# Attention and expert routing: one product for values and row sums, slots from two scans, normalised rows on ScalarE

## The diff under test

Values: the pad holds ones in the lanes beside each head's values, so one product gives the values in 16 lanes and the row sum in the other 16. ScalarE copies the bank, VectorE picks the other head's lanes over the copy, and a shuffle brings the reciprocal to the lanes of the values. Normalised rows: ScalarE makes xn (from the third batch on) and z as x*scale + shift, and Pool makes the shift, -mean*scale. Slots: two scans, joined by one addition, with one product fewer between them; the slot is split into a tile and a place in the tile, so that the one-hot matrix has 128 columns and not 320. The transposes of the first expert's rows follow each gather.

```diff
+            negated = [0]
+            def scale_of(mv, rs, have_mv, added, have_rs, count, shift, have_shift):
                 wait(pool, have_mv, count)
                 nc.gpsimd.tensor_tensor(rs[:], mv[:, :, 1], eps[:], ALU.add).then_inc(added, 1)
+                nc.gpsimd.tensor_tensor(neg_mean[:], mv[:, :, 0], minus_one[:], ALU.mult).then_inc(s_neg, 1)
...
                 nc.gpsimd.tensor_tensor(rs[:], rs[:], minus_half[:], ALU.pow).then_inc(have_rs, 1)
+                pool.wait_ge(s_neg, negated[0])
+                wait(pool, have_rs, count)
+                nc.gpsimd.tensor_tensor(shift[:], neg_mean[:], rs[:], ALU.mult).then_inc(have_shift, 1)
...
                 for j in range(J):
+                    if j == J - 1 and g == 0 and exists(b - 1):
+                        copy_values(b - 1, 1)
                     act.wait_ge(p_t, J * (G * b + g) + j + 1)
...
+            def copy_values(b, g):
+                act.wait_ge(p_pv, G * b + g + 1)
+                wait(act, e_o, G * (b - 1) + g + 1)
+                nc.scalar.copy(pv_sums[:, g].rearrange("p c s -> p (c s)"), pv_bank(b, g)[:]).then_inc(e_pv, 1)
...
+            def z_normalised(b):
+                act.wait_ge(s_shift2, b + 1)
...
+                for t in range(T):
+                    ins = nc.scalar.activation(z[:, t], x2[:, t], ACT.Identity, scale=rs2[:, t:t + 1],
+                                               bias=shift2[:, t:t + 1])
+                ins.then_inc(e_z, 1)
             for b in STEPS:                                   # ScalarE's order
                 if exists(b):
                     exponential(b, 0)
+                    if exists(b + 2) and b + 2 >= ACT_XN:
+                        rows_normalised(b + 2)
                     exponential(b, 1)
                 if exists(b + 2):
                     ctx_and_quarter(b + 2)
+                if exists(b - 1) and b - 1 != B - 1:
+                    z_normalised(b - 1)
...
+                if exists(b):
+                    copy_values(b, 0)
+                if b == B - 1:
+                    copy_values(b, 1)
...
+            def pick(b, g):
+                bank = pv_bank(b, g)
...
+                V.copy_predicated(pv_sums[:, g, 1], upper_lanes, bank[:, 0:S]).then_inc(s_pick, 1)
+                V.copy_predicated(pv_sums[:, g, 0], upper_lanes, bank[:, S:2 * S]).then_inc(s_pick, 1)
             def normalise(b, g):
-                V.reciprocal(recip_rows[:], bank[:, S:2 * S]).then_inc(s_recip, 1)
+                V.reciprocal(recip_rows[:], pv_sums[:, g, 1]).then_inc(s_recip, 1)
...
+                V.stream_shuffle(recip_own[:], recip_rows[:], mask=[(lane + HD) % RB for lane in range(RB)]).then_inc(s_own, 1)
...
-                V.tensor_tensor(o_t[:, g], bank[:, 0:S], recip_rows[:], ALU.mult).then_inc(e_o, 1)
+                V.tensor_tensor(o_t[:, g], pv_sums[:, g, 0], recip_own[:], ALU.mult).then_inc(e_o, 1)
...
-                    normalise(b - 1, 1)                       # VectorE's order
+                    pick(b - 1, 1)
                 if exists(b + 1):
                     front_q(b + 1)
-                if exists(b + 2):
+                if exists(b - 1):
+                    normalise(b - 1, 1)
+                if exists(b + 2) and b + 2 < ACT_XN:
                     front_xn(b + 2)
...
                 if exists(b):
-                    normalise(b, 0)
+                    pick(b, 0)
                 if exists(b + 1):
                     largest(b + 1, 2)
-                if exists(b - 1):
-                    back_z(b - 1)
...                                                           # behind largest(b + 1, 3) and split_max(b + 1)
+                if exists(b):
+                    normalise(b, 0)
                 if b == B - 1:
+                    pick(b, 1)
                     normalise(b, 1)
...
                 for s in range(2):                            # TensorE, weighted_values
                     for j in range(J):
-                        mm(bank[RB * j:RB * (j + 1), 0:S], v_pad[:, b % 3, H // G * g + 2 * j + s],
-                           probs[0:SK, g, j, s], start=s == 0, stop=s == 1)
-                for s in range(2):
-                    for j in range(J):
-                        ins = mm(bank[RB * j:RB * (j + 1), S:2 * S], ones_pad[:, s],
-                                 probs[0:SK, g, j, s], start=s == 0, stop=s == 1)
+                        ins = mm(bank[RB * j:RB * (j + 1), s * S:(s + 1) * S], v_pad[:, b % 3, H // G * g + 2 * j + s],
+                                 probs[0:SK, g, j, s])
...
+            link(V.tensor_tensor_scan(order_of[:], equal[:], zeros_row[:], stats[:, 5:6], ALU.add, ALU.add), False)
+            link(V.tensor_tensor_scan(rank_above[:], above[:], zeros_row[:], stats[:, 6:7], ALU.add, ALU.add))
...
-            pe.wait_ge(counted, 18)
-            mm(small[:, 0:1], earlier_tile[:], stats_bf[:, 2:3]).then_inc(summed, 1)
-            pe.wait_ge(counted, 19)
-            mm(bank_a[:, P:2 * P], slot_flat[:], to_position[:]).then_inc(slot_pos_ps, 1)
+            mm(bank_a[:, P:2 * P], slot_flat[:], to_position_h[:]).then_inc(slot_pos_ps, 1)
...
-                    for m, (at, rows) in enumerate(SLOTS):
-                        ins = mm(bank_b[0:rows, 6 * m:6 * m + 6], one_hot[:, par, t, at:at + rows],
-                                 token_info[:, t, bass.ds(i, 1)].rearrange("p a c -> p (a c)"),
-                                 start=t == 0 and m == 0, stop=t == NT - 1)
+                    ins = mm(bank_b[:, 0:6 * NM], one_hot[:, par, t],
+                             info_by_tile[:, par, t].rearrange("p m c -> p (m c)"), start=t == 0, stop=t == NT - 1)
...
+            for m, (at, rows) in enumerate(SLOTS):            # TensorE, the first expert's rows
+                pe.wait_ge(gathered[0][m], 16)
+                for k, bank in enumerate((bank_a, bank_b)):
+                    to = bank[:, at:at + rows] if m < NM - 1 else small2[:, k * rows:(k + 1) * rows]
+                    ins = tr(to, xe[0:rows, 0, m, k * P:(k + 1) * P], ident[0:rows, 0:rows])
```

More of the change, by code:

```diff
@@ L89, in xattn_moe @@
         add_rows_of = sb("add_rows_of", [P, H, SK], BF16)
-        ones_pad = sb("ones_pad", [SK, 2, RB])
+        upper = sb("upper", [P, 1], I32)
         expert_of_p = sb("expert_of_p", [P, 2])
@@ L93, in xattn_moe @@
         minus_half = sb("minus_half", [P, 2])
+        minus_one = sb("minus_one", [P, 2])
+        shift1, shift2, neg_mean = (sb(n, [P, T]) for n in ("shift1", "shift2", "neg_mean"))
         eps = sb("eps", [P, 2])
@@ L119, in xattn_moe @@
         recip_rows = sb("recip_rows", [P, S])
+        recip_own = sb("recip_own", [P, S])
         o_t = sb("o_t", [P, G, S])
@@ L176, in xattn_moe @@
         stats_bf = sb("stats_bf", [P, 4], BF16)
-        slot_flat = sb("slot_flat", [P, P])
+        rank_above = sb("rank_above", [P, P])
+        slot_flat = sb("slot_flat", [P, P], F16)
+        to_position_h = sb("to_position_h", [P, P], F16)
         active = sb("active", [P, 8])
@@ L182, in xattn_moe @@
         order_i = sb("order_i", [1, E + 1], I32)
-        slot_of = sb("slot_of", [P, NT, E + 2])
+        slot_of = sb("slot_of", [P, NT, E])
+        place = sb("place", [P, NT, E + 2])
+        tile_edge = sb("tile_edge", [P, NM + 1])
+        reach = sb("reach", [P, NT, E, NM + 1], BF16)
+        in_tile = sb("in_tile", [P, NT, E + 2, NM], BF16)
+        info_by_tile = sb("info_by_tile", [P, 2, NT, NM, 6], BF16)
         gate_rest = sb("gate_rest", [P, 2, NT, E])
-        slot_number = sb("slot_number", [P, CAP], F16)
+        place_number = sb("place_number", [P, P], F16)
         token_info = sb("token_info", [P, NT, E + 2, 6], BF16)
-        one_hot = sb("one_hot", [P, 2, NT, CAP], BF16)
+        one_hot = sb("one_hot", [P, 2, NT, P], BF16)
         spare_row = sb("spare_row", [P, NM])
@@ L201, in xattn_moe @@
         xe = sb("xe", [P, 2, NM, D])
+        pv_sums = xe[:].rearrange("p a m d -> p (a m d)")[:, 0:2 * G * S].rearrange("p (g c s) -> p g c s", g=G, c=2)
         xe_t = sb("xe_t", [P, KD, CAP])
@@ L222, in xattn_moe @@
         st_out = [sem(f"st_out{p}") for p in range(2)]
+        s_neg, s_shift1, s_shift2 = sem("neg_mean_ok"), sem("shift1_ok"), sem("shift2_ok")
         s_unit, s_unit2, s_unit_eps, s_rs3, s_base, s_base_out = (sem(n) for n in (
@@ L235, in xattn_moe @@
             "scores_ps", "max_ok", "max_hi_ok", "max_mid_ok", "addend_ok", "addend_t_ps", "addend_t_ok"))
-        p_t, e_exp, p_pv, s_recip, e_o = (sem(n) for n in (
-            "scores_t_ps", "probs_ok", "pv_ps", "recip_ok", "o_t_ok"))
+        p_t, e_exp, p_pv, e_pv, s_pick, s_recip, s_own, e_o = (sem(n) for n in (
+            "scores_t_ps", "probs_ok", "pv_ps", "pv_copied", "pv_picked", "recip_ok", "recip_moved", "o_t_ok"))
         p_o, e_x2, s_bn2, s_mv2, s_add2, s_rs2, s_x2b, e_z, p_zt, e_zt, p_lg, e_lg = (sem(n) for n in (
@@ L240, in xattn_moe @@
             "z_t_ok", "logits_ps", "logits_ok"))
-        dve_b = sem("dve_b")
```

(155 more changed lines are left out.)

## The computation

```python
# x (8,256,256), ctx (8,77,256), mask (8,256,77); 16 heads of 16; 8 experts, top 2
q, k, v = heads(layernorm(x) @ wq + bq), heads(ctx @ wk + bk), heads(ctx @ wv + bv)
attn = softmax(where(mask == 0, -1e9, q @ k.T / sqrt(16)))
x = x + merge(attn @ v) @ wo + bo
z = layernorm(x)
logits = z.reshape(N, 256) @ Wr + br                 # N = 2048
top_vals, top_idx = top_k(logits, 2); w = softmax(top_vals)
key_mat = where(flat_idx == arange(8)[:, None], w_flat, -1e30)
kv, ki = top_k(key_mat, cap)                         # cap = 320 slots for each expert
y = gelu(z[tok] @ W1 + b1) @ W2 + b2
out = zeros.at[tok].add(y * gate) + z
return x + layer_norm(out, gamma, beta)
```

## Where the time went without the edit

| what | us |
|---|---|
| median of 3 runs (lowest, highest) | 305.24 (305.01, 305.79) |
| the profiled execution: its time, its span | 306.81, 305.0 |
| TensorE busy, share of the span | 232.0, 76% |
| VectorE busy, share of the span | 186.7, 61% |
| ScalarE busy, Pool busy | 67.4, 94.5 |
| a batch, 80.1 to 101.1: TensorE, VectorE, ScalarE busy | 20.17, 14.94, 6.30 of 21.0 |
| last batches, 164 to 200: TensorE, VectorE busy; granted clock | 28.15, 18.38; 0.70 |
| search, 200 to 238: TensorE, VectorE busy; granted clock | 5.55, 34.12; 0.50 |
| one copy of a bank, 128x512, on ScalarE | 0.59 |

### One profiled run, no edit

One profiled execution on the slowest core, in us unless ns is written; L12 is line 12 of the kernel. 1 busy time (PEld: TensorE's weight loads), 2 busy tenths in 40 slices (PEclk: granted clock), 3 DMA queues, 4 the chain that ended last, 5 costly groups with the idle time before them and its releaser, 6 DMA issues.

```text
span 305.0 us, 5239 instructions
## 1 busy us (share of the span) xinstructions
PE 232.0 (76%) x1793; PEld 153.6 (50%) x1793; DVE 186.7 (61%) x650; ACT 67.4 (22%) x143; POOL 94.5 (31%) x150
## 2 busy tenths in 40 slices
PE   1999879999899899899996997421121677999950
PEld 0846446466575666564763665220010565686830
DVE  5385555966965957759457466378899761026162
ACT  2114234043223241340420320000000003442200
POOL 2844010641621424406106115300000047224662
PEclk9999999999999999999997596755555555999995
DMA  7433000130420600400302104120008913201410
GB/s 221 115 107 94 20 2 0 52 113 0 133 63 2 193 2 0 141 0 8 134 0 101 39 3 138 63 75 0 1 1 266 319 42 82 87 18 57 120 43 27
DMA packets 19960, 21.96 MB, mean 72 GB/s; under 512 B 3902, under 2 KB 18492, under 8 KB 19932
## 3 DMA queue, kind: packets, MB, share of 16 engines
q1 hardware_dynamic: 17564, 17.15, 17.7%
q0 software_dynamic: 1136, 3.28, 3.7%
q10 hardware_dynamic: 1232, 1.18, 1.2%
HBM read 11.25 MB, written 10.35 MB: 71 GB/s over the span
## 4 chain that ended last, share of the span: by engine, by line
PE 57%; DVE 24%; issue 6%; POOL 6%; DMA 3%; ACT 2%; SPq 0%; DVEq 0%; POOLq 0%; ACTq 0%
PE bank_a L1157 17%; PE t_ps L1157 14%; PE n_ps L1157 12%; PE bank_b L1157 10%; DVE junk L1021 5%; DVE neg_max L770 2%; DVE k_quads L759 2%; DVE recip_rows L789 2%; POOL out L524 2%; DMA ctx_in<-in_ctx 2%; DVE z L821 1%; PE bank_b L1160 1%; PE bank_a L1160 1%; POOL rs_y L533 1%; DVE candidates L1029 1%
## 5 line engine op out<-in xcount | busy, mean ns | idle before, releaser
L602 ACT ACTIVATE probs<-t_ps 77x512 f32<-77x512 f32 x64 | 32.7, 591 | 48.5 <-PE t_ps L1157 48.5
L789 DVE RECIPROCAL recip_rows<-bank_b 128x256 f32<-128x256 f32 x15 | 26.4, 1757 | 23.4 <-PE bank_b L1157 20.0
L426 POOL TENSOR_TENSOR rs<-mv,eps 128x2 f32<-128x2 f32 x16 | 3.7, 232 | 113.0 <-DVE mv L811 78.5
L770 DVE TENSOR_REDUCE neg_max<-n_ps 128x8 f32<-128x616 f32 x30 | 23.7, 790 | 14.7 <-PE n_ps L1157 14.7
L1157 PE MATMUL n_ps<-k_quads,q_t 64*128 64x308 f32 x120 | 24.1, 479 | 0.5 <-DVE q_t L747 0.5
L501 POOL DMA_INDIRECT xe<-z_table,source_row x6 | 6.4, 1061 | 50.7 <-DVE target_row L1097 49.5
L1157 PE MATMUL t_ps<-xe_t,w_sb 128*128 128x320 f32 x64 | 20.2, 479 | 1.0 <-ACT b_t L673 1.0
L1157 PE MATMUL n_ps<-counts,same_expert 128*128 128x3 bf16 x16 | 3.0, 187 | 22.5 <-DVE junk L1021 22.5
L1157 PE MATMUL t_ps<-q_t,k_quads 32*77 32x256 f32 x256 | 18.6, 406 | 0.0
L1157 PE MATMUL t_ps<-addend_t,add_rows_of 125*77 125x256 bf16 x128 | 17.6, 283 | 0.7 <-ACT addend_t L635 0.5
L1157 PE MATMUL n_ps<-w_sb,probs 128*128 128x256 f32 (+1 forms) x96 | 18.0, 382 | 0.0
(11 more groups left out here) (259 smaller groups left out, 464.4 us busy)
## 6 DMA issues: line engine op xcount, KB each, us to landing
w_sb<-in_L_ffn_W SPq DMA_DIRECT2D x4, 1024.0 KB, 9.3
x_in<-in_x SPq DMA_DIRECT2D x8, 256.0 KB, 2.9
z_table<-z SPq DMA_DIRECT2D x8, 256.0 KB, 2.2
state_table<-z SPq DMA_DIRECT2D x8, 256.0 KB, 2.6
state_table<-x_beta SPq DMA_DIRECT2D x8, 256.0 KB, 2.8
out<-base SPq DMA_DIRECT2D x8, 256.0 KB, 3.0
state_table<-state_rows SPq DMA_DIRECT2D x1, 640.0 KB, 3.2
mask_in<-in_mask_BxSxS_ik SPq DMA_DIRECT2D x8, 77.0 KB, 3.1
```

Source lines behind the costliest of these rows:

```text
L426: nc.gpsimd.tensor_tensor(rs[:], mv[:, :, 1], eps[:], ALU.add).then_inc(added, 1)
L602: nc.scalar.activation(probs[0:SK, g, j].rearrange("k s q -> k (s q)"), t_ps[0:SK, j], ACT.Exp).then_inc(e_exp, 1)
L770: V.tensor_reduce(neg_max[:, t, g], n_banks(b, k)[:, :, 0:J * SK].rearrange("p i (m k) -> p i m k", k=SK), AX.X, ALU.max, negate=True).the ...
L789: V.reciprocal(recip_rows[:], bank[:, S:2 * S]).then_inc(s_recip, 1)
```

## Timing with the edit

New time over old: 1.040, so slower.

The changed kernel takes 321.29 us (median of 4 runs, 316.78 to 324.84) against 305.51 us before: it is slower, ratio 1.040 (95% interval 1.032 to 1.048). The ratio is taken from the two faster of the four runs, because the other two lie over 1.5% above the fastest; the mean granted clock of the four follows their times (0.791 at 324.84, 0.799 at 323.54, 0.815 at 319.04 and 0.819 at 316.78 us).

The account below looks back on a forecast made before the run. TensorE, busy 20.2 of 21.0 us a batch, seemed the limit, then a ring of waits of some 21.1 us; -1 + 0.5 + 3.5 - 4.3 = -1.3, leaning lower, gave 303.5 us, range 298.5 to 308.5.

Parts of the forecast that it names:

- a ring of waits: Chain around one batch, from output product through x2, statistics, Pool, z, copy and picks; forecast to take over at some 21.1 us.
- the 1.9 us a batch saved by halving the products: TensorE, weights times values: sixteen products with the ones pad go, 0.93 us net per half of the heads; not regained.
- +0.5 for the five batches: Five middle batches: with the ring at some 21.1 us, they give +0.5 us together.
- the 0.7 set down: z on ScalarE, one step of the ring between output product and next tile's largest score: about 0.7 us.
- Pool's steps: In the ring, behind x2 and its statistics: Pool's add, negation, power and shift, 1.5 us with the 0.70 us power.
- The terms that were given a time: Ring steps: Pool's 1.5 us, z about 0.7, copy 0.6, two picks about 0.75, reciprocal 1.76, shuffle about 0.35.
- The step that failed: Ring sum around the batch: some 21.1 us against a 21.0 us batch before, so +0.5 us for five middle batches.
- the last batch grow by 3.5 us: Last batch, nothing hides the ring: last output product moves back about 3 us, last z costs 0.5 more.
- routing and the transposes give 4.3 us: Routing: exchange and wide product go (-1.1), slot map net of place arithmetic -1.6; transposing two row tiles early saves 1.6.
- The slot map: Routing: shrinks from 48 products, 4.76 us, to 16 on a third of the columns, about 2.2 us.
- the first batch give 1 us: First batch, ahead of the five middle ones: forecast to change by about -1 us.
- The way to the other side: Picks and shuffle 0.3 us dearer each: ring grows about 1 us a batch, near 309 us; slower by over 0.3%: 0.33.

## Review

### Why the prediction was wrong

The prediction was 303.5 us, a gain of about 2; the kernel went from 305.5 to 321.3 us. The main cause is TensorE's clock. The change puts z, the normalised rows, on ScalarE ahead of the copy of the value bank. So the next score maximum waits for the mean, the power, the shift, z, the copy and the two picks (VectorE's masked copies); this chain comes round once in a batch, a ring of waits. TensorE, which waits for that maximum, stands idle for 1.7 us in each batch (3.6 in the last of the five), and behind most of these waits it falls to the half clock (granted 0.50) for some 6 us. Such a batch takes 23.9 us, where it took 21.0 before and takes 21.5 when the wait is filled. Two runs show it: three products that nobody reads, put into the wait, brought the kernel from 321.3 (316.8 to 324.8) to 310.9 us (308.7 to 312.4), and putting ScalarE's copies ahead of z brought it to 297.8, faster than before.

Point by point:

- The prediction said that the 1.9 us a batch saved by halving the products would be lost again, since a ring of waits takes over: right. With ScalarE's copies ahead of z, which shortens the ring, a batch takes about 20 us with the same products.
- It put the ring at 21.1 us, +0.5 for the five batches: too short, but not the main error. At full clock it takes 21.5 us, chiefly because z on ScalarE takes 1.09 us for its two halves and not the 0.7 set down; the shuffle takes 0.43 and not 0.35. No row stood behind 0.7 and 0.35. Pool's steps took 1.34 us (148.87 to 150.21) of the 1.5 set down, the picks 0.77 of 0.75. The terms that were given a time add up to 5.7 of the 21.1 us, so the rest of that sum can't be followed. With the clock held in four of the five batches they cost +2.7 us together.
- The step that failed is silent: the sum priced every product at full speed, although a ring that takes over means that TensorE begins to wait. The five batches lost +10.0 us more to the half clock, measured between two profiles by filling the wait; by the ratios 1.040 and 1.016 filling the wait gives back some 7 us in the whole kernel. The trace before had the warning: TensorE waited 2.0 us for a largest score at the end of the middle batches, up to 164.00 us, and the granted clock was 0.50 from 165 us on.
- It let the last batch grow by 3.5 us: right in kind, 5.8 measured in the profile. Its copies do wait for z, and changing that order in the last batch alone shortens it by 3.1 us. The rest goes with the half clock, which is argued and not tested: the kernel before also entered this stretch at 0.50 and was back at 1.00 within 8 us, the changed one was at 0.50 for the first 14 us of it.
- It had routing and the transposes give 4.3 us: 3.5 up to the first expert product (55.3 to 51.7 us from the first routing step), of which 0.6 is lost again behind it. The slot map fell from 4.76 to 2.56 us, where 2.2 was priced.
- It had the first batch give 1 us: the kernel is 0.9 us behind when the third batch's score maximum has been split. In the profile a half-clock stretch lies there too (24 records of transposed scores at 41.1 us took 3.14 us, where 1.94 is full speed).
- The way to the other side was named as dearer picks and a dearer shuffle, near 309 us. The ring was the right place, the reason was not: the picks were priced to 0.02 us, the shuffle to 0.08.

In the trace the granted clock is at 0.50 behind a wait of 1.68 us for VectorE, in batch after batch. The Trainium skill, in "TensorE: Matmul & The Clock Gate", section "HAM oscillation — how this bites in real kernels", tells of a loop whose waits between groups of products send TensorE back to the half clock in every round; there the waits are for DMA. The trace agrees in kind, but its wait is shorter than those of that loop, and it is the only long one in its batch. The same page, section "What's actually happening", has two levels, 1.2 and 2.4 GHz; the granted 0.50 and 1.00 here fit them.

How much an execution loses is not fixed: four of the changed kernel took 316.8 to 324.8 us. Why the first of the six waits in the profile leaves the clock at 1.00 and the others, as long or longer, do not is open.

### What to carry to other kernels

When work is taken from the engine that sets the pace, write down the ring of waits around one round, and ask whether that engine now waits; if it is TensorE, price the products behind the wait at both clocks. An operation that frees a buffer or feeds a pick goes ahead of a longer one in an engine's fixed order when it does not depend on it: here the order of two calls on ScalarE was worth some 20 us (ratio 1.040 to 0.976; the medians are 321.3 and 297.8). Work that nobody needs, put into a wait, can be a quick test of whether the clock is what is lost.

### What the runs showed of the hardware

- A wait of 1.7 us in a batch in which TensorE was else busy (19.1 of 21.5 us at nearly full clock) was followed, four times of five, by some 6 us at the half clock; four transposes took 1.09 us there, and 0.63 us in the kernel before at the full clock. With 0.38 us left of the wait the clock stayed in four of five batches. With the copies ahead of z it fell in one of five, behind a wait of 1.09 us.
- Scale and shift of 128x256 float32 on ScalarE, with both from SBUF columns, took 0.59 us, as long as its copy of a bank of twice as many elements (0.59) and longer than the scale and shift by VectorE before the change (0.40).
- The reciprocal of 128x256 takes 1.75 us from SBUF and 1.76 us from PSUM: moving its source gave nothing.
